# V's bias in its rank rows, the second norm's scale and shift behind the transposes for three tiles of four, and residuals, norms and transposes that follow each output tile

## The diff under test

V's bias goes into the rank rows as K's did: a second one-row product in `rank_sums`, so that `context` on ScalarE and `context_lo` on VectorE are one operation each for a tile in place of four. VectorE interleaves denominators, contexts, residuals and norms tile by tile. For tiles 0 to 2 the second norm before the transposes is one operation without scale and shift (`normalise`); ScalarE applies scale and shift as it takes the transposed tile (with a float32 copy, `h32`, that VectorE subtracts from), and VectorE applies them to the untransposed tile later, in `hidden`. On TensorE the transposes of tiles 0 and 1 stand behind the output products of tiles 1 and 2. The core of the diff:

```diff
@@ -1542,7 +1545,8 @@
             load_xt(0, k)
         load_w(1)
         sp.wait_ge(ident_ok, 7)
-        sp.dma_start(bk_row, io["bk_row"]).then_inc(cols_in, 16)
+        for i in range(2):
+            sp.dma_start(b_rows[i], io["b_rows"][i:i + 1]).then_inc(cols_in, 16)
         load_adj(0, 0)
         load_w(2)
         load_x(1, 0)
...
@@ -1627,10 +1631,10 @@
         pool.memset(ones_row, 1.0).then_inc(ident_ok, 1)
         pool.memset(ones[:], 1.0).then_inc(ident_ok, 1)
         pool.memset(rank_cols, 0.0).then_inc(ident_ok, 1)
-        pool.memset(bk_at, 0.0).then_inc(ident_ok, 1)
+        pool.memset(b_at, 0.0).then_inc(ident_ok, 1)
         pool.wait_ge(ident_ok, 7)
-        pool.memset(bk_at[:, 2:4], 1.0).then_inc(rank_cols_ok, 1)
-        pool.memset(bk_at[:, 34:36], 1.0).then_inc(rank_cols_ok, 1)
+        pool.memset(b_at[:, 2:4], 1.0).then_inc(rank_cols_ok, 1)
+        pool.memset(b_at[:, 34:36], 1.0).then_inc(rank_cols_ok, 1)
 
         def inverse_std(n, q):
 
...
@@ -1753,10 +1757,20 @@
 
             result = task_bank(task)
             wait_filled(act, task)
-            if task[0] in ("TQ", "H"):
+            if task[0] == "TQ":
                 q = task[-1]
-                to = tq[0] if task[0] == "TQ" else h2t[0]
-                act.copy(to[:, :, q * P:(q + 1) * P], result.rearrange("p (k s) -> p k s", k=KT)).then_inc(act_took, 1)
+                act.copy(tq[0][:, :, q * P:(q + 1) * P], result.rearrange("p (k s) -> p k s", k=KT)).then_inc(act_took, 1)
+            elif task == ("H", QT - 1):
+                act.copy(h2t[0][:, :, T - P:T], result.rearrange("p (k s) -> p k s", k=KT)).then_inc(act_took, 1)
+            elif task[0] == "H":
+                q = task[-1]
+                if q > 1:
+                    wait_taken(act, ("H", q - 2))
+                for k in range(KT):
+                    act.activation(h32(q)[:, k], result[:, k * P:(k + 1) * P], ACT.Identity,
+                                   scale=scale2_col[:, k:k + 1], bias=bias2_col[:, k:k + 1]).then_inc(ctx_h32_ok, 1)
+                act.wait_ge(ctx_h32_ok, QT + KT * (q + 1))
+                act.copy(h2t[0][:, :, q * P:(q + 1) * P], h32(q)).then_inc(act_took, 1)
             elif task[0] == "K":
                 act.copy(kst[:, task[2], 0], result).then_inc(act_took, 1)
             elif task[0] == "Q":
...
@@ -1791,10 +1805,7 @@
         def context(q):
 
             act.wait_ge(ctx_raw_ok, q + 1)
-            cols = slice(q * P, (q + 1) * P)
-            for m in range(PAIRS):
-                act.activation(ctx[0][:, m, cols], sums[:, 0, q % 2, m * P:(m + 1) * P], ACT.Identity,
-                               bias=bv[:, m:m + 1]).then_inc(ctx_ok, 1)
+            act.copy(ctx[0][:, :, q * P:(q + 1) * P], sums[:, 0, q % 2].rearrange("p (m t) -> p m t", m=PAIRS)).then_inc(ctx_h32_ok, 1)
 
         def copy_den():
 
...
@@ -1899,9 +1910,10 @@
         context(2)
         context(3)
         split(1)
-        for q in range(QT):
+        for q in range(QT - 1):
             take(("H", q))
         split(2)
+        take(("H", QT - 1))
         for f in range(FT):
             act.wait_ge(up_ok, f + 3)
             if f >= 2:
...
@@ -2070,17 +2083,16 @@
             if q == 0:
                 dve.wait_ge(acc_ok, PAIRS)
             if q > 1:
-                dve.wait_ge(ctx_ok, PAIRS * (q - 1))
-                dve.wait_ge(ctx_lo_ok, PAIRS * (q - 1))
+                dve.wait_ge(ctx_h32_ok, q - 1)
+                dve.wait_ge(ctx_lo_ok, q - 1)
             dve.tensor_tensor(sums[:, 0, q % 2].rearrange("p (m t) -> p m t", m=PAIRS), acc_sb[:, :, q * P:(q + 1) * P],
                               w_ps[:, q % 2].rearrange("p (m t) -> p m t", m=PAIRS), ALU.mult).then_inc(ctx_raw_ok, 1)
 
         def context_lo(q):
             cols = slice(q * P, (q + 1) * P)
-            for m in range(PAIRS):
-                dve.wait_ge(ctx_ok, PAIRS * q + m + 1)
-                dve.scalar_tensor_tensor(ctx[1][:, m, cols], sums[:, 0, q % 2, m * P:(m + 1) * P], bv[:, m:m + 1],
-                                         ctx[0][:, m, cols].bitcast(F32), ALU.add, ALU.subtract).then_inc(ctx_lo_ok, 1)
+            dve.wait_ge(ctx_h32_ok, q + 1)
+            dve.tensor_tensor(ctx[1][:, :, cols], sums[:, 0, q % 2].rearrange("p (m t) -> p m t", m=PAIRS),
+                              ctx[0][:, :, cols].bitcast(F32), ALU.subtract).then_inc(ctx_lo_ok, 1)
 
         def guard():
 
...
@@ -2169,19 +2181,6 @@
                 dve.tensor_tensor(ht[:, q], bo_b, ht[:, q], ALU.add).then_inc(end_rows_ok, 1)
             if u in WO_LO:
                 out_weights_lo(WO_LO.index(u))
-        inverse_den(0)
-        inverse_den(1)
-        context(0)
-        context(1)
-        context_lo(0)
-        context_lo(1)
-        inverse_den(2)
-        inverse_den(3)
-        context(2)
-        context(3)
-        context_lo(2)
-        context_lo(3)
-
         def residual(q):
             dve.wait_ge(attn_ok, q + 1)
             if q == 0:
...
@@ -2189,20 +2188,34 @@
             dve.tensor_tensor(ht[:, q], attn_bank(q), ht[:, q], ALU.add).then_inc(h1_ok, 1)
             moments(1, q)
 
+        def normalise(q):
+            dve.wait_ge(rstd_ok, QT + q + 1)
+            dve.tensor_scalar(ht[:, q], ht[:, q], mv[:, 1, q, 0:1], rstd[:, q:q + 1],
+                              ALU.subtract, ALU.mult).then_inc(z_ok, 1)
+
+        inverse_den(0)
+        inverse_den(1)
+        context(0)
+        inverse_den(2)
+        context_lo(0)
+        context(1)
+        inverse_den(3)
+        context_lo(1)
+        context(2)
         residual(0)
+        context_lo(2)
+        context(3)
+        normalise(0)
+        context_lo(3)
         residual(1)
-        for q in range(2):
-            less_mean(1, q, scale2)
-        for q in range(2):
-            times_rstd(1, q, bias2)
         residual(2)
+        normalise(1)
         take(("H", 0))
+        normalise(2)
         take(("H", 1))
         residual(3)
-        for q in range(2, QT):
-            less_mean(1, q, scale2)
-        for q in range(2, QT):
-            times_rstd(1, q, bias2)
+        less_mean(1, QT - 1, scale2)
+        times_rstd(1, QT - 1, bias2)
         take(("H", 2))
         take(("H", 3))
 
...
@@ -2218,6 +2231,10 @@
                 if q == 0:
                     dve.wait_ge(whole_x_in, 32)
                 dve.wait_ge(filled, place["H", q] + 1)
+                if q < QT - 1:
+                    dve.tensor_tensor(ht[:, q], ht[:, q], scale2, ALU.mult).then_inc(end_rows_ok, 1)
+                    dve.tensor_tensor(x_own[:, q], x_own[:, q], bias2, ALU.add).then_inc(end_rows_ok, 1)
+                    dve.wait_ge(end_rows_ok, QT + 3 * q + 2)
                 dve.tensor_tensor(ht[:, q], ht[:, q], x_own[:, q], ALU.add).then_inc(end_rows_ok, 1)
             if f == 10:
                 guard_over_partitions()
...
@@ -2363,14 +2380,14 @@
                 pe.wait_ge(w_lo_ok[by], count)
             if i == 0:
                 pe.wait_ge(rank_split_ok, 2)
-                pe.wait_ge(cols_in, 32)
+                pe.wait_ge(cols_in, 48)
                 pe.wait_ge(rank_cols_ok, 6)
             for k in range(KT):
                 for n, (a, b) in enumerate(((0, 0), (1, 0), (0, 1))):
                     last = pe.matmul(rank_ps[i][at], rank_split[a][:, k * HD:(k + 1) * HD], (wk, wv)[i][b][:, k],
-                                     start=(k == 0 and n == 0), stop=(k == KT - 1 and n == 2 and i == 1))
-            if i == 0:
-                last = pe.matmul(rank_ps[i][at], bk_at[:, 0:HD], bk_row, start=False, stop=True)
+                                     start=(k == 0 and n == 0), stop=False)
+            row = slice(32 * i, 32 * i + 1)
+            last = pe.matmul(rank_ps[i][at], b_at[row, 0:HD], b_rows[i], start=False, stop=True)
             last.then_inc(rank_sum_ok, 1)
 
         def turn_first_cols():
...
@@ -2512,14 +2529,16 @@
         products(len(units) - 2)
         products(len(units) - 1)
         denominators(1)
-        spread_inverse(0)
-        spread_inverse(1)
+        for q in range(3):
+            spread_inverse(q)
         for q in range(QT):
             for m in range(PAIRS):
                 attention_out(m, q)
             if q == 0:
-                spread_inverse(2)
                 spread_inverse(3)
+            else:
+                if q < 3:
+                    turn(("H", q - 1))
 
         def up(f, targets=slice(0, T)):
             if f >= 2:
...
@@ -2544,8 +2563,10 @@
 
 
         for half in range(2):
-            turn(("H", 2 * half))
-            turn(("H", 2 * half + 1))
+            if half == 0:
+                turn(("H", 2))
+            else:
+                turn(("H", 3))
             wait_taken(pe, ("H", 2 * half + 1))
             for f in range(2):
                 up(f, slice(half * T // 2, (half + 1) * T // 2))
```

(33 more changed lines are left out.)

## What the kernel has to compute

```python
hs = layer_norm(h_source, ln1_scale, ln1_bias)
ht = layer_norm(h_target, ln1_scale, ln1_bias)
q = (ht @ Wq + bq).reshape(T, H, HD) / jnp.sqrt(jnp.float32(HD))
k = (hs @ Wk + bk).reshape(S, H, HD)
v = (hs @ Wv + bv).reshape(S, H, HD)
...
ctx = jnp.einsum('hts,shd->thd', probs, v).reshape(T, D)
attn = ctx @ Wo + bo
...
ht = ht + attn
ht = layer_norm(ht, ln2_scale, ln2_bias)
...
ff = jax.nn.gelu(ht @ W1) @ W2
return ht + ff
...
x = _layernorm(x + layer(x, ...), axis=-1)
```

## Where the time went without the edit

| | |
|---|---|
| time, median of 3 runs | 581.89 us (581.45 to 581.95) |
| the profiled execution: time | 581.35 us |
| the profiled execution: span of its slowest core | 579.5 us |
| TensorE matmul (PE) busy | 547.6 us, 95% of the span |
| VectorE (DVE) busy | 459.0 us, 79% |
| ScalarE (ACT) busy | 313.7 us, 54% |
| chain that ended last | PE 73%, DVE 14%, ACT 6%, issue 5% |

### One profiled run, no edit

The page is one execution under the profiler, slowest core; times in us unless marked ns, Lnnn a source line. Parts: engine busy times, 40 slices in busy tenths (PEclk is TensorE's granted clock), DMA queues, the critical chain, the costliest instruction groups (busy, mean ns, idle before and its releaser), DMA issues.

```text
span 579.5 us, 9274 instructions; the slowest of 8 cores (578.5 to 579.5 us)
## 1 busy us (share of the span) xinstructions
PE 547.6 (95%) x3511; PEld 362.6 (63%) x3511; DVE 459.0 (79%) x560; ACT 313.7 (54%) x393; POOL 71.5 (12%) x61
## 2 busy tenths in 40 slices
PE   4798989999999999999999999999999897999995
PEld 1666646666666655666666666666643376888884
DVE  5877688689999988998998899789969896544436
ACT  1575445667555655655565565566559743243330
POOL 2430001001001000100100010000000123443431
PEclk9998999999999999999999999999999998999998
DMA  8843154323223221331323111310044209000002
GB/s 232 277 130 90 2 160 80 76 73 93 15 80 102 29 93 37 92 56 40 106 24 92 40 37 3 110 37 1 2 141 150 59 15 287 5 1 0 2 2 77
DMA packets 35791, 42.70 MB, mean 74 GB/s; under 512 B 17347, under 2 KB 17347, under 8 KB 35738
## 3 DMA queue, kind: packets, MB, share of 16 engines
q1 hardware_dynamic: 35738, 42.01, 27.6%
HBM read 40.72 MB, written 1.11 MB: 72 GB/s over the span
## 4 chain that ended last, share of the span: by engine, by line
PE 73%; DVE 14%; ACT 6%; issue 5%; DMA 0%; ACTq 0%; POOLq 0%; SPq 0%; POOL 0%; DVEq 0%
PE f_w_ps L2322 22%; PE f_acc_ps L2415 15%; PE f_s_ps L2403 14%; PE f_acc_ps L2531 8%; PE f_acc_ps L2541 4%; DVE f_sums L2057 3%; PE f_w_ps L2311 3%; PE f_s_ps L2541 3%; ACT f_prob L1864 3%; ACT f_prob_late L1864 3%; DVE f_prob_late L2038 2%; DVE f_prob L2038 2%; PE f_w_ps L2302 1%; PE f_acc_ps L2370 1%; DVE f_stats L1924 1%
## 5 line engine op out<-in xcount | busy, mean ns | idle before, releaser
L2322 PE MATMUL f_w_ps<-f_wkv,f_zt 64*128 64x512 f32 x768 | 186.2, 391 | 0.0
L2322 PE MATMUL f_w_ps<-f_zt,f_wkv 64*128 64x512 f32 x720 | 180.0, 391 | 0.2 <-DVE f_kst L2015 0.2
L2322 PEld LDWEIGHTS f_w_ps<-f_zt,f_wkv 64*128 64x128 f32 x720 | 133.4, 186 | 17.6 <-DVE f_kst L2015 0.7
L2322 PEld LDWEIGHTS f_w_ps<-f_wkv,f_zt 64*128 64x128 f32 x768 | 137.8, 186 | 10.0
L2403 PE MATMUL f_s_ps<-f_q,f_kst 64*128 64x512 f32 x726 | 113.3, 414 | 5.0 <-ACT f_prob_late L1864 1.9
L1864 ACT ACTIVATE f_prob_late<-f_s_ps,f_top,f_x_scale 128x1024 f32<-128x1024 f32 x60 | 72.5, 1208 | 75.2 <-PE f_s_ps L2403 64.7
L1864 ACT ACTIVATE f_prob<-f_s_ps,f_top,f_x_scale 128x1024 f32<-128x1024 f32 x61 | 73.7, 1208 | 72.6 <-PE f_s_ps L2403 62.7
L2403 PEld LDWEIGHTS f_s_ps<-f_q,f_kst 64*128 64x128 f32 x726 | 62.6, 184 | 59.4 <-issue 23.9
L2038 DVE TENSOR_TENSOR f_prob<-f_prob,f_edge 128x1024 f32<-128x1024 f32 x60 | 73.2, 1220 | 22.4 <-ACT f_prob L1864 21.7
L2038 DVE TENSOR_TENSOR f_prob_late<-f_prob_late,f_edge 128x1024 f32<-128x1024 f32 x60 | 73.3, 1221 | 15.1 <-ACT f_prob_late L1864 15.1
L2057 DVE TENSOR_TENSOR f_sums<-f_sums,f_prob 128x1024 f32<-128x1024 f32 x60 | 73.4, 1223 | 2.6 <-ACT f_prob L1864 0.7
(11 more groups left out here) (145 smaller groups left out, 573.6 us busy)
## 6 DMA issues: line engine op xcount, KB each, us to landing
f_xt<-in_xt SPq DMA_DIRECT2D x32, 256.0 KB, 4.5
f_adj<-in_adj_t SPq DMA_DIRECT2D x16, 512.0 KB, 5.0
f_w_raw<-in_w SPq DMA_DIRECT2D x4, 2048.0 KB, 13.0
f_z<-in_x SPq DMA_DIRECT2D x28, 256.0 KB, 2.9
f_ht<-in_h_target SPq DMA_DIRECT2D x4, 256.0 KB, 3.6
f_sums<-in_Wq SPq DMA_DIRECT2D x2, 512.0 KB, 7.0
f_v<-in_x SPq DMA_DIRECT2D x1, 1024.0 KB, 10.6
f_sums<-in_Wk SPq DMA_DIRECT2D x2, 512.0 KB, 13.9
```

The source lines that it names most:

```text
L2322: last = pe.matmul(task_bank(task), x, y, start=((part, k, i) == (0, 0, 0)), stop=False)
```

## Measured

About level: a run takes 0.46% more time than it did.

The kernel after takes 584.67 us (median of 8 runs) against 581.76 us: the ratio is 1.0046, with a 95% interval of 1.0037 to 1.0056, so it is slower by some 2.7 us. Some executions of either kernel run disturbed, with a low clock on one die; every ratio here leaves them out, so a median that still holds them can stand higher than its ratio.

The account below looks back on a forecast made before the run. The prediction took TensorE's queue order to decide, alternating with VectorE around the output product. It put +1.0 us at the start and -0.3 to 0 around the output product, giving 582.6 us, range 580.8 to 584.0.

Parts of the forecast that it names:

- The start: Ahead of the first scores on TensorE: V's bias as a second one-row product adds 1.00 us, with nothing to hide it.
- The way to the output tiles: Around the output product: removing eight small bias operations per pair of tiles shortens the way to each output tile; no size given.
- The order: Last stage: about 2.5 us wait at tile 1's transposes replaces the 2.24 us pause; 486.0 us against 487.61, gaining 1.6 us.
- the clock takes it back: Output tile 3: the clock falls behind the new pause as it did behind the old, costing the same 1.7 us.
- the new pause: TensorE's wait at tile 1's transposes, between output tiles 2 and 3: 1.81 us plus some 0.68 for the norm, about 2.5.
- the old pause: TensorE's 2.24 us idle ahead of the first half of the up products; clock 0.62 for 4.48 us behind it, costing 1.7.
- The way to slower: The clock falls at the new pause and again ahead of the up products' second half: 1.7 us on top, 584.4 us.

## Review

### Why the prediction was wrong

The main cause of the measured 584.67 us (1.0046 of before): TensorE ran 1.0 us longer at the start for V's bias product, and in the last stage its clock fell once more on the slowest core than before, 1.5 us. With the bias product left out and the wait at tile 1's transposes filled with eight products whose results are overwritten, the kernel took 0.9997 of the time before.

- The start: V's bias was to cost 1.0 us, as a product behind V's rank sums with nothing to hide it. Right: on the chain the product takes 1.00 us, the last stage begins 1.0 us later in the median core, and without it the ratio falls by 0.0019 (1.1 us).
- The way to the output tiles was to get shorter without the eight small bias operations per pair of tiles. It did so for the second alone: from the start of the last stage on the slowest core, the first output tile begins after 5.92 us (before 5.16), the second after 9.89 (10.01), the third after 13.10 (12.86). Ahead of the first, TensorE now also spreads the third tile's denominators; ahead of the third it has the first transposes.
- The order: TensorE was to wait about 2.5 us at tile 1's transposes, because VectorE takes tile 2's residual and moments first, and to save the pause ahead of the up products (the first products of the feed-forward part). The wait came as forecast, 2.37 us, and on the slowest core the second half of the up products begins 29.32 us into the stage, against 29.09 before; a gain of up to 0.3 was forecast, the measured 0.23 us are a loss. The prediction's own terms, 1.6 us gained by the order and 1.7 lost by the clock, add up to a loss of 0.1 and not to that gain.
- The step that failed is "the clock takes it back", the sentence that let the new pause cost the same one loss of 1.7 us as the old pause did. The size of one fall was about right: output tile 3 takes 4.60 us on the slowest core, 3.0 with the wait filled, 1.6 us more; the old fall, by the same products on other cores, was 1.5 (4.64 us against 3.14). The number of falls was not. The old pause of 2.24 us, ahead of the first half of the up products, had made the clock fall on two of eight cores in the profiled execution of before, one of them the slowest; in that of after the new one did so on all eight, and on the slowest core it fell again for the second half of the up products (7.39 us against 5.88, granted clock 0.76 against 1.00). I had read one core of before and taken its fall for the rule. The way to slower that the prediction named, a second fall of 1.7 us and 584.4 us in all, is what the profiled execution shows, and I had given it too little weight: the range ended at 584.0.
- Eight additional products of 128x512 in the wait show the clock's share apart: the wait for VectorE stays, output tile 3 goes to 3.00 us on every core, the slowest core is left with one fall, and the ratio goes from 1.0046 to 1.0024, 1.3 us.
- The wait is no part of following each output tile; it comes from where one norm stands. With tile 1's norm ahead of tile 2's residual, and GpSimd's passes over the feed-forward weights held until that norm and tile 2's copy are done, TensorE waited 0.27 us, the clock fell nowhere in this stage in the profiled execution, and the kernel took 0.9984 (0.9973 to 0.9995) of the time before. The norm early without the hold gained nothing (1.0058), since the norm then ran beside GpSimd and took 2.56 us in place of 0.54.

What stays open is why the clock falls at the second half on some cores and not on others: the pause directly ahead of it is 1.40 us after, with the wait filled, and with GpSimd held, and the half was slow on one, four and none of eight cores; with the bias product left out it was five, and there output tile 3 was slow on only four. The traces do show what goes with it. In the four kernels that leave the wait unfilled at 2.28 to 2.37 us (after, the bias product left out, the norm early, and both), the clock was low already in the four transposes right behind the wait on 14 of 32 cores, where they took 0.81 to 1.12 us in place of 0.66, and on none of these was the second half slow; of the 18 cores with transposes of at most 0.66 us it was slow on 17, whether output tile 3 had been slow (10 cores) or not (7). So whether the second half is slow goes with where the clock first fell; what sets that place, no run here shows. The Trainium skill, TensorE: Matmul & The Clock Gate, section "HAM oscillation — how this bites in real kernels", describes a kernel whose products begin slow behind each of its waits. The traces agree that a wait of 1.40 us or more precedes every one of these slow blocks, but not every wait of the same length has one.

### What to carry to other kernels

A pause that is moved isn't paid the same way in its new place: count on how many cores the clock falls at it, and price the slowest core with one fall more. When two engines take turns tile by tile, the operation that the other engine waits for goes ahead of anything that itself waits for that engine. Before a VectorE operation is moved, look at what GpSimd runs at its new time.

### What the runs showed of the hardware that was not expected

- A one-row product of 1x64 by 1x512 in float32 takes TensorE 1.0 us on the chain, as two instructions, while a product of 128x512 with the high or low parts takes about 0.24 us (2.90 us for twelve).
- VectorE and GpSimd hold each other up both ways. A normalise of 128x512 took 2.56 us beside a GpSimd pass of 2.35 us and 0.54 alone; a pass took 2.86 us where VectorE had begun a copy with both inputs in SBUF 0.03 us ahead of it (486.73 and 486.76 us in the kernel after). Moments of 128x512, with one input, took their usual 0.69 us beside a pass (473.61 and 473.28 us there). The kernel before had shown it already: its product of two inputs in SBUF (L2213) took 0.69 us alone and 2.00 beside a pass (490.47 and 492.39 us).
- Eight products without use in a wait made the kernel 1.3 us faster (1.0046 to 1.0024 of before).
